# Unread matrix products issued in front of TensorE's waits in the attention blocks

**Trace summary.** How to read it: one execution, slowest core, us unless ns; L and a number is a source line. 1 busy time by engine, 2 the same in 40 slices (tenths; PEclk the granted TensorE clock), 3 DMA queues, 4 the chain that set the end, 5 groups by cost and what they waited for, 6 DMA issues and landing times.

```text
span 795.6 us, 14626 instructions
## 1 busy us (share of the span) xinstructions
PE 558.9 (70%) x5044; PEld 381.2 (48%) x5093; DVE 563.5 (71%) x1172; ACT 417.2 (52%) x758; POOL 269.3 (34%) x431
## 2 busy tenths in 40 slices
PE   0794586786786876865966875552179998989934
PEld 0453333444344434443543443331168887978824
DVE  4576726857878778678578577563859998988913
ACT  0253223566567566665665666661166675857600
POOL 4000403314224143143152112120236778787540
PEclk9996667788798888898988966555579999999975
DMA  6200000635435334344354355671457889898632
GB/s 221 93 2 0 1 1 27 120 71 90 80 74 102 64 71 98 66 86 79 73 91 82 67 101 99 120 127 33 148 172 193 256 213 265 220 250 243 139 49 96
DMA packets 176408, 87.18 MB, mean 110 GB/s; under 512 B 139082, under 2 KB 168225, under 8 KB 176353
## 3 DMA queue, kind: packets, MB, share of 16 engines
q1 hardware_dynamic: 167521, 74.41, 38.7%
q0 software_dynamic: 8832, 12.06, 8.4%
HBM read 43.46 MB, written 9.44 MB: 66 GB/s over the span
## 4 chain that ended last, share of the span: by engine, by line
DVE 27%; PE 24%; issue 13%; POOL 11%; ACT 10%; DMA 6%; DVEq 6%; SPq 1%; POOLq 1%; ACTq 0%
DVE nmx L1548 7%; ACT p16f L1243 5%; POOL ysum L673 5%; DVEq L1873 4%; DMA ysum<-stage,scratch 3%; PE slot L828 3%; DVE msb L1483 2%; PE slot L702 2%; POOL qm_flat L593 2%; PE mbank L702 2%; PE mbank L800 2%; PE tbank L759 2%; PE tbank L756 1%; DMA fa_flat<-xrows,scratch 1%; PE tbank L771 1%
## 5 line engine op out<-in xcount | busy, mean ns | idle before, releaser
L1243 ACT ACTIVATE p16f<-slot,nb,qsc 128x1024 f16<-128x1024 f32 x128 | 154.1, 1204 | 83.1 <-POOL nb L613 82.8
L1548 DVE TENSOR_REDUCE nmx<-slot 128x1 f32<-128x1024 f32 x128 | 155.5, 1219 | 57.8 <-PE slot L828 57.1
L828 PE MATMUL slot<-kT_flat,qT 128*128 128x512 bf16 x207 | 86.3, 487 | 53.3 <-ACT p16f L1243 47.8
L613 POOL TENSOR_SCALAR nb<-nmx,qsc 128x1 f32<-128x1 f32 x128 | 34.0, 266 | 248.8 <-DVE nmx L1548 236.4
L673 POOL DMA_INDIRECT ysum<-stage,scratch x46 | 80.9, 1759 | 43.2 <-DVE stage L1880 22.6
L581 POOL TENSOR_TENSOR rstd<-ve,neg_half 128x1 f32<-128x1 f32 x32 | 17.6, 549 | 149.9 <-DVE ve L1451 128.1
L839 PEld LDWEIGHTS obank<-vint,scratch 128*128 128x128 f16 x1024 | 45.9, 103 | 24.8 <-issue 9.2
L1374 ACT ACTIVATE ex_flat<-slot,scratch 128x256 f32<-128x256 f32 x115 | 55.2, 480 | 3.2 <-PE slot L702 3.2
L1352 ACT ACTIVATE stage<-obank 128x1024 f16<-128x1024 f16 x23 | 23.5, 1023 | 55.8 <-PE obank L1071 55.8
L1206 ACT ACTIVATE stage<-tbank 128x512 f32<-128x512 f32 x54 | 31.7, 598 | 37.4 <-PE tbank L759 37.2
L839 PE MATMUL obank<-vint,scratch 128*128 128x16 f16 x1024 | 47.3, 173 | 5.1 <-DMA scratch<-p16f 5.1
(11 more groups left out here) (353 smaller groups left out, 1485.5 us busy)
## 6 DMA issues: line engine op xcount, KB each, us to landing
scratch<-in_L_ffn_w_dram SPq DMA_DIRECT2D x46, 640.0 KB, 5.5
scratch<-p16f SPq DMA_TRANSPOSE x128, 3.1
cs_flat<-in_ctx_dram SPq DMA_DIRECT2D x1, 1024.0 KB, 5.5
xs<-in_x_dram SPq DMA_DIRECT2D x1, 1024.0 KB, 8.4
ysum<-scratch SPq DMA_DIRECT2D x1, 1024.0 KB, 4.6
xrows<-xr SPq DMA_DIRECT2D x8, 128.0 KB, 2.0
cs_flat<-ysum SPq DMA_DIRECT2D x2, 512.0 KB, 4.4
out_dram<-qm_flat SPq DMA_DIRECT2D x8, 128.0 KB, 1.8
```

The lines of the kernel that those rows point to most:

```text
L613: nc.gpsimd.tensor_scalar(nb[:, s:s + 1], nmx[:, s:s + 1], qsc[:, s:s + 1], LN_P, ALU.mult, ALU.add).then_inc(bias_ready, 1)
L828: last = mm(slot[s % 2][:, t * 512:(t + 1) * 512], qT[:, s // 2, s % 2, :], kT[:, s // 2, t * 512:(t + 1) * 512], start=True, stop=True)
L1243: fn(p16[:, s % NP, :], slot[s % 2][:, :], ACT.Exp, scale=qsc[:, s:s + 1], bias=nb[:, s:s + 1], accum_out=sm[:, s:s + 1]).then_inc(exp_rea ...
L1548: nc.vector.tensor_reduce(nmx[:, s:s + 1], slot[s % 2][:, :], op=ALU.max, axis=AX.X, negate=True).then_inc(negmax_ready, 1)
```

**Old kernel.**

| quantity | value |
|---|---|
| time, median of 3 runs | 808.34 us (801.45 to 809.51) |
| profiled execution | 797.4 us, span 795.6 us |
| PE busy | 558.9 us (70%) |
| DVE busy | 563.5 us (71%) |
| ACT busy | 417.2 us (52%) |
| mean granted TensorE clock | 0.817 of full speed |

**Reference program.**

```python
x = x + tanh(g_xattn[0]) * L0_xattn(layernorm(x), ctx, gamma)      # A: 8 heads, softmax over feature pairs
x = x + tanh(g_ffn[0]) * L0_ffn(layernorm(x), gate_w, up_w, ...)   # B: silu(gate) * up, then down
# second attention, 16 heads of 16 features, quantized
q, k, v = fq(q * scale), fq(k), fq(v)
attn = fq_unsigned(softmax(q @ k.T))                               # per head 128 x 1024 in a block
x = x + tanh(g_xattn[1]) * ((attn @ v) @ Wp + bp)
x = x + tanh(g_ffn[1]) * moe(layernorm(x))                         # 12 experts, the top 3 of each token
```

**Change tried.**

`keep_awake` issues products of 256 columns whose result nobody reads, into the upper half of `obank`. A table gives how many are issued in each step, by the kind of block: after the scores and in front of the side work, and after the values. A block with both kinds of side work gets 53, block 6 gets 90, block 7 gets 120 (8 in each of 15 steps), 528 in all.

```diff
+        AWAKE = {(True, True): ({0: 6, 5: 8, 8: 8}, {4: 3, 6: 6, 7: 2, 14: 10, 15: 10}),
+                 (False, True): ({0: 6, 5: 8}, {4: 6, 6: 10, 7: 6, 8: 10, 9: 4, 10: 4, 11: 6, 12: 6, 13: 10, 14: 10, 15: 10}),
+                 (False, False): ({}, {s: 8 for s in range(H) if s != 3})}
...
+            def keep_awake(count):
+                for _ in range(count):
+                    mm(obank[:, D:2 * D], wah[:, 0, 0:P], wah[:, 0, 0:D], start=True, stop=True)
+
             def body(b, first, more, has_a, has_b):
+                before_m, after_v = AWAKE[(has_a, has_b)]
                 for s in range(H):
                     scores(b, s, first)
+                    keep_awake(before_m.get(s, 0))
                     m_use(b, s, first, has_a, has_b)
                     extra(b, *unit(EARLY, s, has_a, has_b))
                     if s >= 4:
                         values_c(b, s - 4, first)
                     elif not first:
                         values_c(b - 1, H + s - 4, False)
+                    keep_awake(after_v.get(s, 0))
                     extra(b, *unit(LATE, s, has_a, has_b))
                     m_use_late(b, s, first, has_a, has_b)
```

**After the run.** Change in run time: -2.9%.

The changed kernel takes 781.29 us (median of 4 runs, 778.9 to 784.32) against 808.92 us for the kernel before in the same sessions. The ratio is 0.9708 with a 95% interval of 0.9661 to 0.9756: 2.9% faster, about 23.6 us of the 806.5 us that 19 further executions of the kernel before gave as their median.

What follows compares the result with a forecast made beforehand. The prediction took the ring of two PSUM slots to set the blocks' pace. Terms of about -7, -7 and perhaps -5 us against +6 to +8 us gave net about -12 us: 796 us, range 783 to 808 us.

Steps and rivals of the forecast that it cites:

- The clock would rise where products stand in waits: Attention blocks: unread products, mostly in front of waits, should keep up TensorE's clock, 0.83 with side work, 0.50 in block 7.
- The first six blocks would give about 6 us net: Blocks 0 to 5: scores about -7 us, side products perhaps -5 us, against products outlasting waits at +1 us a block.
- 7 from the scores: Six blocks before block 6: a third of 48 ring turns, 16 times 0.46 us shorter, about -7 us.
- 5 from side work: Six blocks before block 6: side products on the chain shrink too at the higher clock, perhaps -5 us.
- the ring of two slots: In the blocks: two PSUM slots set the pace, TensorE waiting for the exponential to free one; 0.46 us shorter a turn.
- the price of outlasting products, 1 us a block: All blocks: unread products longer than their wait, above all at low clock, cost +1 us a block, +6 to +8 us.
- The low clock: Blocks with side work: the clock averages 0.83, so about a third of their time is spent at the lower level.
- The last two blocks would give 7 us: Blocks 6 and 7: 16 turns of the ring, each 0.46 us shorter (1.05 less 0.59), about -7 us.
- The way to the other side, VectorE taking over the pace: In the blocks: VectorE, busy 29.05 of 40 us, sets the pace, unread products delay scores; 816 us.

**Why the direction was right and the gain twice the forecast.**

The main cause of the measured 2.9% is TensorE's clock in the attention blocks. With the 534 unread products cut to 16 columns, same places, same order, the kernel took 803.4 us and kept only 0.3% of gain, at block clocks of 0.55 to 0.87; with their full 256 columns it took 781.3 us at 0.94 to 1.00. Four products in almost every step instead of the chosen places still brought it to 788.3 us (ratio 0.9775). In four middle blocks with both kinds of side work, each measured from one normalization of a block's output to the next, length and clock go together, though not exactly (0.97 goes with lengths from 52.3 to 53.5 us):

| kernel | length of the four blocks, us | their clock |
|---|---|---|
| products of 16 columns | 54.0, 53.5, 55.5, 56.8 | 0.87, 0.87, 0.85, 0.79 |
| products only in the last two blocks | 53.5, 55.4, 56.4, 56.4 | 0.87, 0.85, 0.79, 0.79 |
| before | 54.0, 53.5, 54.9, 55.4 | 0.84, 0.87, 0.88, 0.85 |
| four products in every step but one | 53.3, 52.8, 54.2, 53.7 | 0.94, 0.97, 0.91, 0.94 |
| changed | 51.9, 52.4, 53.5, 52.7 | 1.00, 0.97, 0.97, 0.94 |
| half the products in the last two blocks | 51.9, 52.4, 53.5, 52.7 | 1.00, 0.97, 0.97, 0.94 |
| products only in the first six blocks | 51.9, 51.9, 52.4, 52.3 | 1.00, 1.00, 0.97, 0.97 |
| counts doubled | 51.9, 51.9, 51.9, 52.3 | 1.00, 1.00, 1.00, 1.00 |

The prediction said 796 us, about 12 us less than before; the gain was 23.6 us by the ratio, and the median lies just under the low end of the range given, 783 us. Point by point:

- The clock would rise where products stand in waits: right. It went from 0.83 to 0.96 in a stretch of the first six blocks and in block 7 from 0.50 to 1.00, that is from 1.2 to 2.4 GHz. The Trainium skill, in "TensorE: Matmul & The Clock Gate", Part 1, says that "the default state is throttled, and activity releases the throttle"; the traces agree, with block 7 at 0.55 when its products were left out or made narrow, at 0.78 with half of them and at 0.94 and more with all of them.
- The first six blocks would give about 6 us net (7 from the scores, 5 from side work, the products for other blocks, less 6 or so for unread products that outlast the wait they stand in front of): this is the step that failed. With products in these blocks alone the kernel was 18.9 us faster. Two terms were mis-sized. Side work was put below the scores, but it dominates TensorE's part of the chain (the work that followed on each other without slack): in one block at a clock of 0.79 the chain held 15.5 us of side work and 2.0 us of scores. The down product of the feed-forward network cost 2.74 us there and 1.49 us in a block at 0.97; the query products 1.28 and 0.65 us. The scores, which the prediction priced by the ring of two slots they are written to, are the smaller part in these blocks.
- The other mis-sized term, the price of outlasting products, 1 us a block: near nothing in the first six. Even twice as many, 106 a block, left three of four blocks at 51.9 us and one at 52.3, all at a clock of 1.00; the one block of the changed kernel at 1.00 took 51.9 us.
- The low clock was taken from a quick execution. The profile of before had a mean clock of 0.817; 19 further executions had 0.790 to 0.809. Up to the sixth normalization the blocks took 337.1 us in that profile, and 345.1 us in the one of a kernel that differs from it only in the last two blocks. So there was more to win than the prediction's rows showed.
- The last two blocks would give 7 us, one saving of 0.46 us on the scores for each of 16 pairs of heads: high, with 4.0 us measured for products in these blocks alone. The saving was about right, 1.05 against 0.62 us for the two score products of a head, but the chain of before passes scores only nine times there, eight times two products and once a single one; two heads are under way at once, in two slots. In the two traces the scores on the chain of these blocks went from 9.0 to 3.4 us and TensorE's other useful products from 2.6 to 1.8 us, while 3.6 us of unread products came onto it, and 4.6 us of waiting for a DMA that transposes the exponentials. So this is where the outlasting products do cost: doubling them added 10.1 us. Halving them saved nothing: the two blocks took 1.0 us more, at clocks of 0.89 and 0.78, with 9.4 us of scores on the chain and still 4.0 us of unread products.
- The way to the other side, VectorE taking over the pace: not at these lengths. VectorE is busy 40.7 of 51.9 us in the shortest blocks, and the blocks got shorter down to that length. What holds a block at 51.9 us with the full clock was not tested.

**What to carry to other kernels.**

When the profile shows a granted clock under 1.00 in a stretch where TensorE's products lie on the chain, price the clock by all products on that chain, side work included, not by the loop that seems to set the pace. Unread products cost nothing here in front of waits that are longer than they are; count them against those waits, and where TensorE has little else to do before the next scores, as in the last two blocks here, look whether they reach the chain themselves. A single trace can be a lucky one: compare its mean clock with those of the other executions before using it as the baseline.

**What the runs showed of the hardware that was not expected.**

- In the first six blocks of the kernel before, TensorE was busy 40 of 54 us in a stretch and its longest wait was 2.4 us, and still the clock averaged 0.84 to 0.88. In block 7 it was busy 16.68 of 31.71 us with no wait over 2.1 us, and the clock averaged 0.55. Many waits of at most 2.4 us went with the 1.2 GHz level for about a quarter of the time in the first case and for nine tenths of it in the second, worked out from these means.
- The number of instructions did nothing for the clock, their width did: 16 columns left it at 0.79 to 0.87 in the four middle blocks, 256 columns brought it to 0.94 to 1.00.
- With the clock up, 1,068 unread products (some 114 us of TensorE time at 0.107 us each) still left the kernel 1.9% faster than without any.
